# Moving GpSimd's and TensorE's side work around a mixture of eight experts

**Profiler page.** The page is one execution under the profiler, slowest core; times in us unless marked ns, Lnnn a source line. Parts: engine busy times, 40 slices in busy tenths (PEclk is TensorE's granted clock), DMA queues, the critical chain, the costliest instruction groups (busy, mean ns, idle before and its releaser), DMA issues.

```text
span 555.0 us, 10232 instructions
## 1 busy us (share of the span) xinstructions
PE 527.9 (95%) x3611; PEld 388.8 (70%) x3611; DVE 368.0 (66%) x700; ACT 353.0 (64%) x695; POOL 269.0 (48%) x251
## 2 busy tenths in 40 slices
PE   9998999999999989998989998999999999999997
PEld 6376777885647877776635556577787888888885
DVE  3898567567626467787665676688286666666665
ACT  3686767564664468888656656567665566666663
POOL 7299574860051000111025879100244888888884
PEclk9999999999999999999999999999999999999999
DMA  7400010710000000000000102000013665657651
GB/s 248 175 3 3 2 34 21 180 44 14 1 0 2 0 1 2 1 2 2 1 0 15 31 13 72 1 1 3 23 29 76 181 180 172 192 160 191 174 128 38
DMA packets 14849, 33.53 MB, mean 60 GB/s; under 512 B 2912, under 2 KB 8432, under 8 KB 14672
## 3 DMA queue, kind: packets, MB, share of 16 engines
q1 hardware_dynamic: 14800, 32.89, 21.0%
HBM read 32.03 MB, written 0.85 MB: 59 GB/s over the span
## 4 chain that ended last, share of the span: by engine, by line
PE 75%; DVE 10%; ACT 6%; issue 6%; POOL 2%; ACTq 0%; DVEq 0%; POOLq 0%
PE bank L1002 9%; PE bank L1004 9%; PE bank L1003 9%; PE bank L693 3%; PE bank L704 3%; ACT wa L1608 3%; DVE top_wide L1959 3%; PE bank L710 3%; PE bank L747 2%; PE bank L1398 2%; PE bank L1272 2%; PE bank L768 2%; PE bank L837 2%; PE bank L805 2%; PE bank L1286 2%
## 5 line engine op out<-in xcount | busy, mean ns | idle before, releaser
L550 POOL TENSOR_TENSOR h_lo<-wc,h_hi 128x512 fp32r<-128x512 f32 x54 | 70.2, 1302 | 13.8 <-ACT h_hi L1668 13.4
L1002 PE MATMUL bank<-xn_hi,w_hi 128*128 128x512 f32 x168 | 66.0, 393 | 0.8 <-DVE xn_lo L2208 0.4
L2197 DVE TENSOR_TENSOR wb<-arena,bank 128x512 f32<-128x512 f32 x64 | 44.0, 688 | 34.3 <-PE bank L1004 34.2
L1004 PE MATMUL bank<-xn_hi,w_lo 128*128 128x512 f32 x168 | 65.5, 390 | 0.0
L1003 PE MATMUL bank<-xn_lo,w_hi 128*128 128x512 f32 x168 | 65.5, 390 | 0.0
L1668 ACT ACTIVATE h_hi<-wc 128x512 fp32r<-128x512 f32 x54 | 34.0, 632 | 37.9 <-DVE wc L2205 28.2
L542 POOL TENSOR_TENSOR w_lo<-ring,w_hi 128x384 fp32r<-128x384 f32 x42 | 42.6, 1015 | 7.3 <-ACT w_hi L1514 7.3
L550 POOL TENSOR_TENSOR h_lo<-arena,h_hi 128x512 fp32r<-128x512 f32 x26 | 33.7, 1296 | 21.3 <-ACT h_hi L1668 21.3
L648 POOL TENSOR_TENSOR x<-x,upd 128x128 f32 x7 | 5.6, 794 | 78.7 <-ACT upd L1524 78.7
L1959 DVE TENSOR_REDUCE top_wide<-bank 128x8 f32<-128x1024 f32 x32 | 37.7, 1220 | 2.4 <-PE bank L805 2.4
L1661 ACT ACTIVATE bank<-bank 128x512 f32<-128x512 f32 x64 | 37.2, 581 | 1.6 <-PE bank L1004 1.6
(11 more groups left out here) (375 smaller groups left out, 1339.4 us busy)
## 6 DMA issues: line engine op xcount, KB each, us to landing
arena<-comb_rows SPq DMA_DIRECT2D x64, 256.0 KB, 4.1
ring<-in_experts SPq DMA_DIRECT2D x42, 192.0 KB, 2.5
ring<-in_experts SPq DMA_DIRECT2D x8, 256.0 KB, 4.0
mats<-in_mats SPq DMA_DIRECT2D x1, 1472.0 KB, 10.2
mats<-in_mats SPq DMA_DIRECT2D x1, 832.0 KB, 6.6
mats<-in_mats SPq DMA_DIRECT2D x2, 320.0 KB, 7.9
x<-in_x_t SPq DMA_DIRECT2D x1, 512.0 KB, 4.4
context<-in_ctx_t SPq DMA_DIRECT2D x1, 512.0 KB, 4.9
```

Source lines behind the costliest of these rows:

```text
L550: nc.gpsimd.tensor_tensor(h_lo[:, v % 3, :], hidden_of(v), h_hi[:, v % 3, :].bitcast(f32), ALU.subtract).then_inc(m_h_lo, 1)
L1002: mm(out, w, x_, start=start, stop=False)
L1004: return mm(out, w_rest, x_, start=False, stop=stop)
L2197: v.tensor_tensor(wb[:, c, :], pair_w[:, slot, c * HALF:c * HALF + HALF], bank[up][:, :], ALU.mult)\
```

**Old kernel.**

| what | value |
|---|---|
| median of 3 runs | 555.8 us (555.64 to 556.77) |
| profiled execution | 556.78 us, span 555.0 us |
| PE / DVE / ACT / POOL busy | 95% / 66% / 64% / 48% |
| granted TensorE clock | 1.00 of full speed |
| GpSimd's four expert rests | 276.56 to 279.97 us |
| TensorE idle before key tile 6 | 1.53 us, until 280.22 us |
| first expert product | 294.09 us |
| GpSimd's late key tiles | 336.29 to 348.81 us |
| VectorE's six query operations | 349.54 to 353.21 us |

**Task.**

```python
logits = xt @ gate_w.T                                  # 8 experts, top 2
weights = top_k(softmax(logits), 2)
for e in range(8):
    h  = silu(xs @ w1[e].T + b1[e])                     # xs = x * weight
    x2 = h @ w2[e].T + b2[e]
    x3 = xs @ w3[e].T + b3[e]
    y  = y + sum(x2 * x3 * mask)
z = silu(xt @ sw1.T) * (xt @ sw2.T) @ sw3.T             # shared
x = x + tanh(g) * (y + z)
# layer 3: attention over the context, 16 heads of 8, q, k, v with bias
```

**Patch.** GpSimd waits for the routing (`m_comb`) before it makes the weight rests of the first four experts, and for the finished x before it splits the late key tiles. TensorE runs the first pair of shared products between key tiles 5 and 6 instead of after tile 7. The last expert's second product, of the second half, writes bank 4 instead of bank 6 and waits for the last weighed tokens instead of the emptying of bank 6; the value product that writes bank 4 next waits for VectorE's last read.

```diff
 # GpSimd
+            pool.wait_ge(m_comb, 4)
             for e in range(4):
                 expert_rest(e)
...
+            pool.wait_ge(x_updated, x_count(5, 1))
             late_keys(1)
 # TensorE
-            for n in range(4, 8):
-                k1_rows(n)
+            k1_rows(4)
+            k1_rows(5)
...
                     k = 2 * f + c
+                    if k == 1:
+                        k1_rows(6)
+                        k1_rows(7)
...
             def late(e, c):
                 pe.wait_ge(e_h, 2 * e + c + 1)
-                if (e, c) != (0, 0):
+                if (e, c) == (7, 1):
+                    pe.wait_ge(e_xs, 16)
+                elif (e, c) != (0, 0):
                     pe.wait_ge(e_v, 2 * e + c)
-                mm(bank[6][:, :], ring[:, e % 4, 2 * P:3 * P], wb[:, c, :], start=True, stop=True)\
-                    .then_inc(e_x2, 1)
+                mm(bank[4 if (e, c) == (7, 1) else 6][:, :], ring[:, e % 4, 2 * P:3 * P], wb[:, c, :],
+                   start=True, stop=True).then_inc(e_x2, 1)
...
             norm_stats(i6, 0)
+            pe.wait_ge(e_v, 16)
             attn_v(1, 0, bank[4])
 # VectorE, late(k)
-                v.scalar_tensor_tensor(wc[:, c, :], bank[6][:, :], col(B2 + e), sq[:, c, :],
+                v.scalar_tensor_tensor(wc[:, c, :], bank[4 if k == 15 else 6][:, :], col(B2 + e), sq[:, c, :],
```

**Outcome.** New time over old: 1.0036, so close to no change.

The changed kernel took 558.14 us (median of 7 runs, 557.13 to 559.02) against 556.13 us (7 runs, 555.64 to 556.77): a ratio of 1.0036, 95% interval 1.0024 to 1.0047, so 2.0 us slower. The forecast was 554.8 us, 0.95 us faster than the 555.8 us known then, with a range up to 556.3 us. One time of the kernel before, 1037.31 us, is that of a slow run and is left out of all ratios.

What follows compares the result with a forecast made beforehand. The prediction took both stretches to be bound by dependences across engines, not by TensorE's load. Its terms, 1.2 + 0.85 - 1.1, gave about 0.95 us gained, so 554.8 us, range 553.5 to 556.3 us.

Steps and rivals of the forecast that it cites:

- The first stretch, ahead of the experts: Key tile split and shared products before the experts: rests held back, products fill TensorE's idle; 1.2 us gained.
- The second stretch, the experts' end: Last expert product gets its own bank and runs earlier, last two additions follow directly on VectorE; 0.85 us gained.
- One or two blocks of the query operations: GpSimd's late key tiles run beside the six query operations before the first scores; 1.1 us lost.
- the forecast's own row: Profile row of the query operation on VectorE: 1.38 us at worst, beside GpSimd's subtraction, against a median of 0.745 us.
- to end the sum at VectorE: At the query operations before the first scores, only 1.1 us of loss was counted, with no term for TensorE's clock.
- The forecast's own worst case: Query operations alternate with three or four GpSimd subtractions, losing about 4 us: near 557.7 us; slower given 0.13.

**Why the prediction was wrong: the price of the moved work.**

The main cause: GpSimd's late key tiles, held back until the experts' sum was done, ran beside the six query operations on which the next scores wait. That lengthened the operations, and the longer idle in front of the scores then cost TensorE its clock. The wait alone, put into the kernel before, cost 5.1 us (561.25 us, ratio 1.0089); the changed kernel without it took 555.02 us, 0.21% faster than before.

- *The first stretch, ahead of the experts, 1.2 us of gain forecast: right.* Holding GpSimd's weight rests back gave the key tile's subtraction its 0.69 us again, and the shared products went into TensorE's idle 1.53 us; the ranking became the next limit. The profile shows 1.07 us, and this part alone made the kernel 0.22% faster (555.05 us).
- *The second stretch, the experts' end, 0.85 us of gain forecast: right in kind, too large.* It measured 0.54 us. The last additions on VectorE did finish about 0.9 us sooner, counted from the first expert product, but the value product on TensorE, between the two parts of the norm, then set the pace. Without the wait, the last product's own bank gave nothing (555.02 against 555.05 us), as an addition beside GpSimd took 1.40 us.
- *One or two blocks of the query operations, 1.1 us of loss forecast: the mechanism was right, the term was mis-sized.* Two subtractions of GpSimd fell into the six operations, as forecast, but the operations took 5.73 us instead of 3.67: 2.06 us. The two that met a subtraction lost 0.69 us (1.44 instead of 0.75) and 0.95 us (1.64 instead of 0.69), where the forecast's own row gave about 0.63 for a block. A third lost 0.43 us (0.91 instead of 0.48) beside GpSimd's multiplication, which the forecast did not count. By runs the term is 1.74 us, the distance between the changed kernel with its idle filled (556.61 us) and one in which two of the four late splits are left out, so that GpSimd is done before the query operations (554.87 us).
- *The step that failed was to end the sum at VectorE.* The forecast let the scores start later and the rest move along unchanged, which put TensorE's clock at nothing without a reason. But the delay stretched TensorE's idle from 0.75 to 2.81 us, and the granted clock, 1.00 through the whole profile of the kernel before, fell to 0.50, which is 1.2 instead of 2.4 GHz: four records of query products took 3.78 us instead of 1.98. The profiled run lost 2.98 us there. Eleven unused matmuls in the gap kept the clock at 1.00 and made the kernel 0.29% faster (556.61 us, 1.0007 against 1.0036), so over the runs this term is 1.6 us; in the six other runs the mean granted clock, 0.996 or 0.997, was higher than the profiled run's 0.994. The Trainium skill, "TensorE: Matmul & The Clock Gate", Part 1, says that "the default state is throttled, and activity releases the throttle"; the trace agrees, with 0.50 behind the idle and 1.00 with the gap filled.

With these terms the sum comes out, as an estimate that mixes stretches of two profiles with a distance between runs: -1.07 - 0.54 + 2.06 + 1.6 = +2.05 us, against 2.0 us measured; with the 1.74 us of the runs in place of 2.06 it is +1.7 us.

The forecast's own worst case, query operations that lose about 4 us, gave a time near the measured one (557.7 us), but by luck: VectorE lost half of that, and TensorE's clock, which that case did not have, most of the rest.

**What to carry to other kernels.**

When side work on GpSimd is moved, list what VectorE does at the new place: here it left additions that cost 0.5 us and met six operations that cost 2. Then ask what waits behind them: a delay that leaves TensorE idle can be priced twice, as the 2.81 us here were, once as the wait and once in the matmuls that follow at half the clock, so look at the idle before the first late matmul and at the granted clock of the window behind it. An idle that can't be removed may be filled with unused matmuls, sized by a measured record so that they end before the wait does: 11 of them gave 1.6 us back, while 22 ran 2.1 us past it and left the kernel no faster (ratio 1.0044 against 1.0036).

**What the runs showed of the hardware.**

- VectorE's operation with two SBUF operands is held by a GpSimd subtraction that began before it: starts at 346.66 and 350.09 us, GpSimd's ends at 347.55 and 351.17, VectorE's own ends some 0.55 us behind either. An operation with one operand in PSUM isn't touched: the norm's two multiplications took 1.28 us together beside the subtraction at 343.39, and 1.29 us in the norm ahead of the experts in the kernel before, where GpSimd rests. The Trainium skill, "SBUF — State Buffer", section "SBUF: two separate sides", calls the shared ports an exclusive lock that whoever starts first holds for the whole instruction; for the subtractions the trace agrees. For GpSimd's multiplication by one scalar it doesn't, and the measurement decides: VectorE's subtraction at 348.96 took its clean 0.69 us in the middle of one that ran from 347.53 to 349.53.
- Such a multiplication isn't free beside VectorE either: VectorE's own multiplication at 348.02 took 0.91 us instead of 0.48 within the same one, and in the kernel before the addition at 336.28 took 1.24 us instead of 0.75 beside one from 336.29 to 337.85. What decides between these cases stays open.
- An idle of 2.81 or 3.11 us on TensorE, after a stretch of work at 1.00, brought the clock to 0.50 in these profiles; 0.75 us and 0.37 us in the same place didn't, nor did the 1.53 us ahead of key tile 6 in the kernel before.
- In the profiled run with 22 matmuls the granted clock also fell to 0.92 and 0.87 between 65 and 80 us, in a stretch that the programs share and in which the kernel before shows 1.00. What brings that on stays open.
